# One stacked chunk per layer, a new order of pair kinds in layer 1, and a spread-out top network in a feature-interaction kernel

## What was changed

There are four parts. (1) In pair 1 of both layers the second chunk now holds one field, field 3, in both halves instead of two fields; its upper 64 weight rows are the high and its lower 64 the low weights, and its matmul with low weights is left out. No slot is empty any more. The first quad is copied in another order for this, so that each tile's copy is four transfers instead of two. (2) The kinds of layer 1's pairs stand in another order. (3) The steps of the top network are placed further apart, reach into the next tile's layer 1, and the last two batches are 6 and 2 tiles long instead of 7 and 1. (4) At the start, tile 0's quads are all loaded before tile 1's transfers, and the dense matmuls are split around the first contraction.

```diff
+STACKED = 1
+FIRST_QUAD = QUAD * 2 - 1
+TURNED_STEP = FIELDS - 1
-KINDS = {1: "WPDPDPDPWW", 2: "WPDPWPDPDP"}
-GATHERS_BEHIND = {1: {3: 1, 5: 1, 7: 5}, 2: {1: 1, 3: 1, 5: 1}}
+KINDS = {1: "WPDPDWPDPW", 2: "WPDPWPDPDP"}
+GATHERS_BEHIND = {1: {3: 1, 6: 1, 8: 5}, 2: {1: 1, 3: 1, 5: 1}}
-BATCHES = [(0, 8), (8, 16), (16, 24), (24, 31), (31, 32)]
+BATCHES = [(0, 8), (8, 16), (16, 24), (24, 30), (30, 32)]
+TOP_STEPS = {(2, 1): 0, (2, 5): 1, (2, 9): 2, (1, 3): 3}
+ADD_STEPS = {(2, 4): 0, (2, 8): 1}
+RELU_STEPS = {(2, 4): 0, (2, 8): 1, (1, 2): 2, (1, 6): 3}
+def field_of(quad, half, i):
+    if quad == 0:
+        return i if half == 0 else FIRST_QUAD - 1 - i
+    return FIRST_QUAD + 2 * QUAD * (quad - 1) + QUAD * half + i
...
+def batches_ending(k, la):
+    return [b for b, (_, end) in enumerate(BATCHES[:-1]) if end == (k if la == 2 else k - 1)]
... first(), TensorE
-                        nc.tensor.matmul(z, w_high[la][:, 2 * i + n, :], moving, start=(j == 0 and n == 0), stop=False)
-                        last = nc.tensor.matmul(z, w_low[la][:, 2 * i + n, :], moving, start=False, stop=False)
+                        last = nc.tensor.matmul(z, w_high[la][:, 2 * i + n, :], moving, start=(j == 0 and n == 0), stop=False)
+                        if (j, n) != (STACKED, 1):
+                            last = nc.tensor.matmul(z, w_low[la][:, 2 * i + n, :], moving, start=False, stop=False)
... the top network on TensorE; VectorE and ScalarE follow ADD_STEPS and RELU_STEPS alike
+            def top(k, la, j):
+                step = TOP_STEPS.get((la, j))
+                for b in batches_ending(k, la):
+                    if step in (0, 1):
+                        mlp1(b, step)
+                    elif step == 2:
+                        mlp2(b)
+                    elif step == 3:
+                        mlp3(b)
-                    for b in ended:
-                        if j == 2:
-                            mlp1(b, 0)
-                        if j == 4:
-                            mlp1(b, 1)
-                        if j == 6:
-                            mlp2(b)
-                        if j == 8:
-                            mlp3(b)
... the start, TensorE
-            pe.wait_ge(s_written[0], 16)
-            for i in range(2 * DENSE_PARTS):
...
+            pe.wait_ge(s_repeated[0], 16)
+            contract_dense(0, DENSE_PARTS)
             pe.wait_ge(s_w0_ready, 1)
             contract0(0)
-            pe.wait_ge(s_w_low, 2)
+            contract_dense(DENSE_PARTS, 2 * DENSE_PARTS)
+            pe.wait_ge(s_w_low, 4)
... the start, the transfer queue
-            spread(0, 0)
-            spread(0, 1)
+            for q in range(QUADS):
+                spread(0, q)
             repeat(sp, 1)
-            spread(0, 2)
             sides(sp, 1)
-            spread(0, 3)
-            spread(0, 4)
... the start, VectorE, once for each layer
+                dve.wait_ge(s_w_low, 2 * la - 1)
+                at = 2 * of_kind(la, "PD").index(STACKED) + 1
+                nc.vector.tensor_copy(w_high[la][HALF:SIZE, at, :], w_low[la][HALF:SIZE, at, :]).then_inc(s_w_low, 1)
```

More of the change, by code:

```diff
@@ L260, in copy @@
                 for a in range(2):
-                    start = rows_of(k, QUAD * a, SCRATCH_ROWS)
-                    quads = bass.AP(start.tensor, start.offset, [[0, half], [2 * QUAD * COLS, QUADS], [1, QUAD * COLS]])
-                    sp.dma_start(x0c[k, :, half * a:half * (a + 1), :].rearrange("q n c -> n q c"), quads).then_inc(s_copied[k % 4], 16)
+                    mine = x0c[k, :, half * a:half * (a + 1), :]
+                    start = rows_of(k, field_of(0, a, 0), SCRATCH_ROWS)
+                    quad = bass.AP(start.tensor, start.offset, [[0, half], [COLS if a == 0 else TURNED_STEP * COLS, QUAD], [1, COLS]])
+                    sp.dma_start(mine[0].rearrange("n (r c) -> n r c", r=QUAD), quad).then_inc(s_copied[k % 4], 16)
+                    start = rows_of(k, field_of(1, a, 0), SCRATCH_ROWS)
+                    quads = bass.AP(start.tensor, start.offset, [[0, half], [2 * QUAD * COLS, QUADS - 1], [1, QUAD * COLS]])
+                    sp.dma_start(mine[1:].rearrange("q n c -> n q c"), quads).then_inc(s_copied[k % 4], 16)
             def spread(k, q):
@@ L272, in spread @@
                 if q == 0:
-                    sp.wait_ge(s_copied[k % 4], 2 * 16 * (k // 4 + 1))
+                    sp.wait_ge(s_copied[k % 4], 4 * 16 * (k // 4 + 1))
                 copies = x0c[k, q, :, :].unsqueeze(1)
@@ L451, in mlp3 @@
                 last.then_inc(s_y, 1)
+            def top(k, la, j):
[7 more added lines that the diff above has]
+                        mlp3(b)
             def period(k):
-                ended = [b for b, (_, end) in enumerate(BATCHES) if end == k]
                 for j in range(PAIRS):
@@ L460, in period @@
                         second(k, 1, j - LAG)
+                    top(k, 1, j)
                 for j in range(PAIRS - LAG, PAIRS):
@@ L467, in period, with contract_dense @@
                         second(k, 2, j - LAG)
-                    for b in ended:
-                        if j == 2:
-                            mlp1(b, 0)
-                        if j == 4:
-                            mlp1(b, 1)
-                        if j == 6:
-                            mlp2(b)
-                        if j == 8:
-                            mlp3(b)
-            pe.wait_ge(s_dense, 2 * 16)
-            pe.wait_ge(s_written[0], 16)
-            for i in range(2 * DENSE_PARTS):
[L481 to L485, removed]
+                    top(k, 2, j)
+            def contract_dense(first, end):
+                for i in range(first, end):
+                    n, m = divmod(i, DENSE_PARTS)
+                    if i >= DENSE_PARTS:
+                        pe.wait_ge(s_dense_taken, i - DENSE_PARTS + 1)
+                    nc.tensor.matmul(dense_bank(i), top1_dense_sb[:, 128 * m:128 * (m + 1)], dense_sb[:, COLS * n:COLS * (n + 1)],
+                                     start=True, stop=True).then_inc(s_dense_mm, 1)
+            pe.wait_ge(s_dense, 2 * 16)
+            pe.wait_ge(s_repeated[0], 16)
+            contract_dense(0, DENSE_PARTS)
             pe.wait_ge(s_w0_ready, 1)
             contract0(0)
-            pe.wait_ge(s_w_low, 2)
+            contract_dense(DENSE_PARTS, 2 * DENSE_PARTS)
+            pe.wait_ge(s_w_low, 4)
             pe.wait_ge(s_wwhole, 2 * 16)
@@ L514, in product @@
                         dve.wait_ge(*low_done(*before))
+                    else:
+                        dve.wait_ge(s_dense_taken, 2 * DENSE_PARTS)
                 else:
@@ L574, in layer @@
                         subtract(k, la, j - VECTOR_LAG)
-                    for b in ended:
-                        if la == 2 and j in (4, 6):
-                            add_dense(b, j // 2 - 2)
+                    if (la, j) in ADD_STEPS:
+                        for b in batches_ending(k, la):
+                            add_dense(b, ADD_STEPS[la, j])
                 for j in range(PAIRS - VECTOR_LAG, PAIRS):
@@ L590, in _ @@
                                         w_high[la][:, :, :].rearrange("p c s -> p (c s)").bitcast(f32), ALU.subtract).then_inc(s_w_low, 1)
+                dve.wait_ge(s_w_low, 2 * la - 1)
+                at = 2 * of_kind(la, "PD").index(STACKED) + 1
+                nc.vector.tensor_copy(w_high[la][HALF:SIZE, at, :], w_low[la][HALF:SIZE, at, :]).then_inc(s_w_low, 1)
             pair_products(0)
-            dve.wait_ge(s_w_low, 2)
-            dve.wait_ge(s_dense_taken, 2 * DENSE_PARTS)
+            dve.wait_ge(s_w_low, 4)
             for k in range(TILES):
@@ L615, in take_left @@
                     act.wait_ge(s_prod[0], 2 * k)
+                for b in batches_ending(k - 1, 1):
+                    act.wait_ge(s_yr, b + 1)
                 nc.scalar.activation(spare_ps[0:PAIR_ROWS, 0, :], left_sb[0:PAIR_ROWS, k % 2, :], ACT.Copy).then_inc(s_left, 1)
@@ L693, in mlp_out, with top @@
                 nc.scalar.activation(y_sb[:, first_column:first_column + n], spare_ps[0:1, 0, 0:n], ACT.Copy).then_inc(s_yr, 1)
+            def top(k, la, j):
+                step = RELU_STEPS.get((la, j))
+                for b in batches_ending(k, la):
+                    if step in (0, 1):
+                        mlp_relu1(b, step)
+                    elif step == 2:
+                        mlp_relu2(b)
+                    elif step == 3:
+                        mlp_out(b)
             def period(k):
-                ended = [b for b, (_, end) in enumerate(BATCHES) if end == k]
                 for j in range(PAIRS):
@@ L705, in period @@
                     if j == 3:
-                        for b in ended:
-                            mlp_relu1(b, 0)
                         take_z0(k + 1)
[L709 to L715, removed]
+                    top(k, 2, j)
             act.wait_ge(s_wsplit, 2 * 16)
@@ L719, in _ @@
```

(8 more changed lines are left out.)

## The program it belongs to

```python
for idx, (W, b) in enumerate(params):                     # three layers, 128 outputs each
    z = jnp.einsum('bhd,bkd,hks->bsd', x0, xk, W) + b[None, :, None]
    z = jax.nn.relu(z)
    if idx != n_layers - 1:
        xk = z[:, :64, :]
        direct.append(z[:, 64:, :])
    else:
        direct.append(z)
logit = jnp.sum(jnp.concatenate(direct, axis=1), axis=-1)  # 256 features
h = jnp.concatenate([logit, dense_ctx], axis=1)            # 272 features
h = jnp.maximum(h @ W_top1 + b_top1, 0.0)
h = jnp.maximum(h @ W_top2 + b_top2, 0.0)
y = h @ W_top3
```

## The kernel as it stood

| what | before |
|---|---|
| time, median of 3 (lowest to highest) | 1250.54 us (1248.36 to 1251.76) |
| the profiled execution: its time, its span | 1247.64 us, 1245.9 us |
| TensorE matmuls busy | 1197.2 us, 96% of the span, 4164 matmuls |
| VectorE busy | 1122.4 us, 90% |
| GpSimd busy | 997.1 us, 80% |
| ScalarE busy | 686.6 us, 55% |
| high product by low weights (line 398) | 960 matmuls, 394 ns each |
| chain of work that ended last | TensorE 81%, VectorE 8%, ScalarE 4% |

### Its profile

How to read it: one execution, slowest core, us unless ns; L and a number is a source line. 1 busy time by engine, 2 the same in 40 slices (tenths; PEclk the granted TensorE clock), 3 DMA queues, 4 the chain that set the end, 5 groups by cost and what they waited for, 6 DMA issues and landing times.

```text
span 1245.9 us, 12571 instructions
## 1 busy us (share of the span) xinstructions
PE 1197.2 (96%) x4164; PEld 782.6 (63%) x4164; DVE 1122.4 (90%) x974; ACT 686.6 (55%) x782; POOL 997.1 (80%) x612
## 2 busy tenths in 40 slices
PE   3799999999999999999999999999999999999997
PEld 1366666666666666666666666666666666666665
DVE  2589999999988999999997999999998899999983
ACT  2355655566544665555555565556654456655643
POOL 6588888988877988888895888898887698885652
PEclk9899999999999999999999999999999999999998
DMA  6887666766755766776675666677665576676310
GB/s 215 339 310 285 243 234 241 284 253 244 265 213 189 290 239 240 276 258 238 235 260 212 249 243 235 235 281 267 238 253 217 189 287 244 238 276 256 122 77 1
DMA packets 82322, 295.03 MB, mean 237 GB/s; under 512 B 11583, under 2 KB 21567, under 8 KB 56528
## 3 DMA queue, kind: packets, MB, share of 16 engines
q1 hardware_dynamic: 72016, 291.58, 62.4%
q0 software_dynamic: 10240, 2.64, 2.1%
HBM read 291.55 MB, written 52.24 MB: 276 GB/s over the span
## 4 chain that ended last, share of the span: by engine, by line
PE 81%; DVE 8%; ACT 4%; issue 2%; DMA 2%; POOL 2%; SPq 0%; DVEq 0%; ACTq 0%
PE z_ps L390 22%; PE z_ps L373 15%; PE z_ps L410 14%; PE z_ps L397 14%; PE z_ps L398 13%; ACT high L627 3%; DVE passing_ps L524 3%; DVE kept L524 3%; DVE low L534 3%; POOL gathered L332 2%; PE spare_ps L440 1%; DMA x_rows<-x0c 1%; PE spare_ps L430 1%; PE spare_ps L431 1%; DMA x0t<-x0t 1%
## 5 line engine op out<-in xcount | busy, mean ns | idle before, releaser
L343 POOL TENSOR_TENSOR low<-kept,high 128x1024 fp32r<-128x1024 f32 x288 | 690.0, 2406 | 161.0 <-ACT high L627 113.0
L524 DVE TENSOR_TENSOR kept<-x_rows,z_ps 128x1024 f32<-128x1024 f32 x448 | 533.0, 1214 | 34.1 <-ACT z_ps L630 34.1
L627 ACT ACTIVATE high<-kept 128x1024 fp32r<-128x1024 f32 x288 | 305.3, 1060 | 229.5 <-DVE kept L524 220.4
L397 PE MATMUL z_ps<-high,w_high 128*128 128x512 f32 x960 | 397.5, 414 | 17.0 <-ACT high L627 17.0
L398 PE MATMUL z_ps<-high,w_low 128*128 128x512 f32 x960 | 378.0, 394 | 0.0
L332 POOL DMA_INDIRECT gathered<-in_table,index_sb x320 | 306.9, 959 | 74.5 <-issue 61.2
L410 PE MATMUL z_ps<-low,w_high 128*128 128x512 f32 x960 | 343.3, 445 | 0.0
L390 PE MATMUL z_ps<-kept,w_whole 128*128 128x512 f32 x640 | 302.4, 595 | 6.4 <-DVE kept L524 6.4
L534 DVE TENSOR_TENSOR low<-passing_ps,high 128x1024 fp32r<-128x1024 f32 x192 | 234.3, 1220 | 27.6 <-ACT high L627 16.5
L524 DVE TENSOR_TENSOR passing_ps<-x_rows,z_ps 128x1024 f32<-128x1024 f32 x192 | 234.8, 1223 | 5.7 <-DMA x_rows<-x0c 5.7
L410 PEld LDWEIGHTS z_ps<-low,w_high 128*128 128x128 f32 x960 | 181.2, 189 | 90.5 <-issue 60.8
(11 more groups left out here) (24 smaller groups left out, 165.7 us busy)
## 6 DMA issues: line engine op xcount, KB each, us to landing
x_rows<-x0c SPq DMA_DIRECT2D x160, 1024.0 KB, 5.3
right_sb<-x0t SPq DMA_DIRECT2D x31, 1792.0 KB
x0c<-x0t SPq DMA_DIRECT2D x64, 640.0 KB, 9.3
left_sb<-x0t SPq DMA_DIRECT2D x96, 80.0 KB
x0t<-x0t SPq DMA_DIRECT2D x32, 234.0 KB, 3.0
gathered<-in_table,index_sb POOLq DMA_INDIRECT x320, 3.2
x0t<-gathered SPq DMA_DIRECT2D x32, 80.0 KB, 2.9
kept<-in_w_split SPq DMA_DIRECT2D x1, 1024.0 KB, 10.0
```

The source lines that it names most:

```text
L343: nc.gpsimd.tensor_tensor(low_of(k, la, j), product_of(k, la, j), high_of(k, la, j).bitcast(f32), ALU.subtract).then_inc(s_low_gpsimd[la], 1)
L397: nc.tensor.matmul(z, w_high[la][:, 2 * i + n, :], moving, start=(j == 0 and n == 0), stop=False)
L524: nc.vector.tensor_tensor(product_of(k, la, j), rows, xk, ALU.mult).then_inc(s_prod[la], 1)
L627: nc.scalar.activation(high_of(k, la, j), product_of(k, la, j), ACT.Copy).then_inc(s_high[la], 1)
```

## Forecast, written ahead of the run

The prediction took TensorE, busy 494.28 of 500 us in the steady stretch, to bound the kernel. Its terms summed as 1250.5 - 14.7 - 7 + 2 + 1 = 1232 us; it forecast 1231 us, range 1222 to 1241.

## Timing with the edit

Faster: a run takes 2.8% less time than it did.

The changed kernel takes 1214.78 us, median of 4 runs (1212.26 to 1217.19), against 1250.63 us of the kernel before (1248.36 to 1251.76, 4 runs). The ratio is 0.9715, with a 95% interval of 0.9691 to 0.9739: 35.9 us less. The profiled execution took 1212.26 us, its span is 1210.5 us (before 1245.9).

The account below looks back on a forecast made before the run.

Parts of the forecast that it names:

- 6 to 8 us: TensorE's waits for ScalarE's rounded products, in layer 1 and at the top network: 6 to 8 us go, 7 in the sum.
- 64 x 0.23 = 14.7 us: TensorE, steady stretch: 64 dropped matmuls with low weights free 0.23 us each, 14.7 us in all.
- VectorE's three D pairs stand close together: Layer 1: closely placed D pairs cause part of TensorE's 17.0 us of waits; W between them helps remove 6 to 8 us.
- Give back 2 us: Steady stretch: VectorE has about 6% slack, the shorter period uses over 1% of it, so 2 us are lost.
- 1 us net: Prologue: first contraction at a slower pace, up to 4 us, partly returned by tile 0's earlier quads; 1 us net lost.
- The strongest way to a slower kernel: Layer 1's end: TensorE waits about 1 us per tile for GpSimd's subtraction, 32 us lost, 1260 us; chance of slower 0.05.

## Afterwards

### Why the prediction was right in direction and too small

Forecast were 1231 us (1222 to 1241; the sum itself comes to 1231.8), measured 1214.78, below the range. A period here is the time of one tile, the distance between the starts of two contractions of layer 0; an ordinary one holds no top network. The gain has three main parts: the 64 dropped matmuls, whose price of 14.7 us was right, and two waits of TensorE for ScalarE's rounded products, one in layer 1 and one at the top network, which were put at 6 to 8 us together and were worth 22.7 by two runs. The step that failed is the size of these waits.

The wait in layer 1 is the larger one and the main cause of the difference. In every ordinary period of the kernel before, TensorE ran out of work in layer 1, because the rounded product of pair 7 (counted from 0) came late from VectorE and ScalarE, and lost 0.45 us. With the new order of kinds alone, and no matmul dropped, the period fell from 35.66 to 35.21 us and the time by 13.5 us, from 1248.89 to 1235.4.

- **"64 x 0.23 = 14.7 us" for the dropped matmuls.** Right in the changed kernel: its period is 34.76 us, 0.45 under that with the new order alone, where 0.46 was forecast. But the matmuls are worth this only together with the new order. Dropped alone from the kernel before they gave 7.5 us (1241.38 against 1248.89): TensorE then reached layer 1's wait 0.23 us sooner and waited it away. The price by the distance of starts (0.23 us), not by the record (394 ns), was the right one. The Trainium skill's page "TensorE: Matmul & The Clock Gate", section "Back-to-back issue gap", gives 216 ns for the isolated gap of a 512-column matmul at the high clock, and 131 ns for a sustained stream with weight loads. The traces here, at a granted clock of 1.00 (2.4 GHz), show about 0.23 us with a weight load ahead of each matmul (starts at 603.25, 603.48, 603.71): near the first figure and far from the second.
- **"6 to 8 us" for the waits that go.** This is the step that failed. The two places were named rightly, but their size was not: the order alone gave 13.5 us, and the top network's old places and batches, put back into the changed kernel, cost 9.2 us (1223.93 against 1214.78), 22.7 together. (The parts come from separate runs and need not add up to the 35.9 measured.) At the top network ScalarE, which works in order, stood up to 4.7 us at activations whose inputs weren't ready, and TensorE's weight loads waited 0.39, 1.35 and 1.36 us behind them: 2.70 us in each of three periods, in which the order alone gains nothing (46.01 against 45.99). The forecast had started from the row of TensorE's matmuls, 17.0 us in 38 waits. Of these 28 are the wait in layer 1, one in each tile but those of the top network, and the row gives each 0.17 us where it cost 0.45; a single one of 4.6 us stands in tile 0. A matmul's record of 0.39 us runs on past the 0.23 us after which the next could start, so it covers the first part of each wait, and short waits vanish whole. The row of the weight loads, 42.7 us in 73 waits of the same kind, was nearer to the truth, though not free of error: 31 of its waits, 0.24 us each, are still there after the change and cost nothing. The busy share of 494.28 of 500 us hid the loss likewise. The Trainium skill's page "Perfetto Trace Analysis", section "Identifying the Most-Contended Engine", warns that the busy share of matmuls is no good measure of how near TensorE is to its limit; the trace agrees, for in that window at 98.9% busy each ordinary period still held a wait of 0.45 us. The page's reason, that pipelined instructions look smaller, is not what hid it here, where the records were longer than the distance between starts.
- **"VectorE's three D pairs stand close together", the reason given for that wait.** Only VectorE's pace is borne out, not the remedy. VectorE needs 10.18 us from the layer's first product to that of pair 7 in both orders, and the rounded product is ready 10.2 us after TensorE's first matmul of the layer in both. With a W pair moved to place 5, four full-precision matmuls that need no rounding, TensorE comes to pair 7 after 10.53 us instead of 9.96 and finds it ready.
- **"Give back 2 us" to VectorE.** Wrong for the changed kernel, where the period holds no such loss, and too small for the old order, where half of the drop was lost (7.5 instead of 14.7 us). What counted was not VectorE's total slack of 6% but the one place in layer 1 where TensorE needs its product.
- **"1 us net" lost at the start.** About right in size, but by luck: not for the reason given, a slower first contraction. That took 9.1 us in the changed kernel and 9.4 with the old start put back, so no slowing shows. What the new start did was move VectorE's wait for tile rows from tile 0 (1.5 us with the old start) to tile 1 (4.1 instead of 0.8 us): with the old start the third contraction stood 2.0 us nearer to the beginning. The time of that run, 1212.04 us, is lower by 2.7 us, but the intervals overlap.
- **The strongest way to a slower kernel**, TensorE waiting about 1 us in each tile for GpSimd's last subtraction of layer 1, did not come. The weight loads name GpSimd 28 times in the trace after, 6.9 us in all, some 0.25 us each. The same 0.24 us stands before a low-product weight load at other places where a full-precision pair ends, with no release named, so nothing is lost there.

By the traces the span's 35.4 us (1245.9 to 1210.5) are then: in 26 ordinary periods 11.7 us from the order and as much from the dropped matmuls (0.45 each), 9.4 us in the three periods with a top network (2.70 of each period's 3.13 from the new places), 2.0 us at the end and 0.5 us at the start.

### What to carry to other kernels

Measure what an engine's work costs, and what it waits, by the distances between starts from one period to the next, and compare with the distance of an undisturbed stretch: busy shares and idle times of overlapping instructions hide waits shorter than the overlap. Before work is taken off the busiest engine, look for the place in the period where it waits for another engine, since what is saved ahead of that place is waited away; mix the kinds of work so that just ahead of that place the busy engine has a piece that the late engine need not feed. In engines that work in order, leave several steps between an instruction and the one that feeds it, for whatever stands behind it waits too.

### What the runs showed that was not expected

The first contraction's start differs between single traces: it stood at 33.64 us in the kernel before and at 35.75 us with the new order of kinds alone, whose start has the same instructions, transfers and data sizes. Why stays open. A difference of 2 us in where the first tile of one trace begins is therefore no evidence. Distances between later contractions are: from the third one on, the ordinary periods of a trace lie within 0.07 us of each other.
